# Score products of 512 columns and finer handovers in a two-layer transformer kernel

**Profile.** One profiled execution on the slowest core, in us unless ns is written; L12 is line 12 of the kernel. 1 busy time (PEld: TensorE's weight loads), 2 busy tenths in 40 slices (PEclk: granted clock), 3 DMA queues, 4 the chain that ended last, 5 costly groups with the idle time before them and its releaser, 6 DMA issues.

```text
span 288.8 us, 5580 instructions; the slowest of 8 cores (286.2 to 288.8 us)
## 1 busy us (share of the span) xinstructions
PE 248.3 (86%) x2003; PEld 199.0 (69%) x2003; DVE 178.5 (62%) x387; ACT 150.8 (52%) x295; POOL 99.5 (34%) x87
## 2 busy tenths in 40 slices
PE   0338979799999998987999997689999998988895
PEld 0128866685665676767899986577777666878895
DVE  5155557976665887218584565987888874047351
ACT  6060742466775766663225173158888567570230
POOL 4300003969881932002202000969980001012120
PEclk9999999999999999999999999999999999999999
DMA  5975003233553103000000000046000000000101
GB/s 109 260 210 138 4 0 92 85 88 91 168 156 90 49 17 100 2 2 0 2 0 2 0 0 3 1 145 166 22 5 4 1 3 2 2 0 2 41 0 43
DMA packets 11594, 15.20 MB, mean 53 GB/s; under 512 B 3168, under 2 KB 8772, under 8 KB 11568
## 3 DMA queue, kind: packets, MB, share of 16 engines
q1 hardware_dynamic: 11568, 14.85, 18.8%
HBM read 14.12 MB, written 0.59 MB: 51 GB/s over the span
## 4 chain that ended last, share of the span: by engine, by line
PE 49%; issue 17%; DVE 12%; POOL 10%; DMA 5%; SPq 4%; ACT 3%; DVEq 0%; POOLq 0%; ACTq 0%
PE ps L580 15%; PE ps L769 6%; PE ps L704 5%; DVE mx L1064 5%; PE ps L723 5%; PE ps L686 4%; PE ps L623 4%; POOL w_fc L1202 3%; DMA probs<-L_cond_b_ada 3%; PE ps L665 3%; PE ps L581 2%; POOL w_stage L1198 2%; PE ps L666 2%; SPq L564 2%; PE ps L602 2%
## 5 line engine op out<-in xcount | busy, mean ns | idle before, releaser
L1064 DVE TENSOR_REDUCE mx<-ps 128x1 f32<-128x512 f32 x128 | 81.9, 684 | 20.4 <-PE ps L686 20.1
L892 ACT ACTIVATE probs<-ps 128x512 f32<-128x512 f32 x128 | 71.8, 598 | 37.1 <-PE ps L704 36.8
L704 PE MATMUL ps<-q_stack,k_stack 128*128 128x256 f32 x256 | 55.0, 304 | 2.4 <-DMA q_stack<-hid 2.4
L704 PEld LDWEIGHTS ps<-q_stack,k_stack 128*128 128x128 f32 x256 | 41.1, 189 | 17.6 <-issue 11.2
L686 PE MATMUL ps<-k_stack,q_stack 128*128 128x512 f32 x128 | 48.3, 403 | 0.0
L723 PE MATMUL ps<-probs,v_sb 128*32 128x256 f32 x512 | 34.3, 385 | 1.6 <-ACT probs L892 1.6
L580 PE MATMUL ps<-hpost,w_fc 128*128 128x256 f32 x216 | 31.8, 287 | 1.6 <-DVE hpost L1032 1.6
L580 PEld LDWEIGHTS ps<-hpost,w_fc 128*128 128x128 f32 x216 | 28.3, 190 | 4.6 <-DVE hpost L1032 3.0
L769 PE MATMUL ps<-w_fc,hid 128*128 128x288 f32 x216 | 30.4, 297 | 0.0
L1207 POOL TENSOR_TENSOR rstd<-veps,neghalf 128x2 f32<-128x2 f32 x8 | 5.6, 698 | 69.0 <-DVE veps L1009 69.0
L769 PEld LDWEIGHTS ps<-w_fc,hid 128*128 128x128 f32 x216 | 29.1, 188 | 0.0
(11 more groups left out here) (138 smaller groups left out, 399.8 us busy)
## 6 DMA issues: line engine op xcount, KB each, us to landing
w_stage<-L_cond_W_fc SPq DMA_DIRECT2D x4, 576.0 KB
w_stage<-L_cond_fc_w SPq DMA_DIRECT2D x4, 576.0 KB
uf<-L_cond_ada_w SPq DMA_DIRECT2D x3, 576.0 KB
probs<-L_cond_W_ada SPq DMA_DIRECT2D x2, 576.0 KB
q_stack<-hid SPq DMA_DIRECT2D x64, 2.0 KB
w_stage<-L_cond_W_qkv SPq DMA_DIRECT2D x2, 432.0 KB
residual<-x SPq DMA_DIRECT2D x2, 288.0 KB, 5.4
uf<-L_cond_W_ada SPq DMA_DIRECT2D x1, 576.0 KB
```

The costliest lines, as they stand in the source:

```text
L704: last = mm(ps[:, HALF * a:HALF * (a + 1)], k_stack[:, p, P * kt:P * (kt + 1)], q_stack[:, i, p, :], start=True, stop=True)
L892: fn(probs[:, n % 2, t % GROUP, :], ps[:, :], ACT.Exp, scale=SCALE).then_inc(free, 1)
L1064: v.tensor_reduce(mx[:, G % MX_RING, qt, 2 * pp + i:2 * pp + i + 1], ps[:, :], AX.X, ALU.max, negate=True).then_inc(free, 1)
```

**Old kernel.**

| | before |
|---|---|
| median of 3 runs | 290.43 us (289.72 to 290.61) |
| profiled execution: its own time | 290.68 us |
| its span, slowest core (all cores) | 288.8 us (286.2 to 288.8) |
| PE busy (matmul) | 248.3 us, 86% |
| DVE busy | 178.5 us, 62% |
| ACT busy | 150.8 us, 52% |
| POOL busy | 99.5 us, 34% |
| granted TensorE clock | 1.00 on every core |
| PE busy in 65 to 95 us (first attention) | 30.00 of 30 us |
| PE busy in 115 to 150 us (end of the first attention, MLP) | 31.22 of 35 us |
| PE busy in 160 to 190 us (start of the second layer) | 24.51 of 30 us |

**Task.**

```python
ada = silu(c) @ W_ada + b_ada            # six vectors of 288: shift, scale, gate for attention and MLP
h = layernorm(x) * (1 + scale_msa) + shift_msa
q, k, v = split(h @ W_qkv + b_qkv)       # 16 heads of 18
o = softmax(q @ k.T / sqrt(18)) @ v
x = x + gate_msa * (o @ W_proj + b_proj)
h = layernorm(x) * (1 + scale_mlp) + shift_mlp
x = x + gate_mlp * (gelu(h @ W_fc1 + b_fc1) @ W_fc2 + b_fc2)   # 288 -> 1152 -> 288
```

**Modification.**

`s2` makes one product of 512 columns (both heads of a pair, 256 queries each, for one tile of 128 keys) where it made two of 256 columns (one head, two key tiles); `pv` reads the probabilities in the new order. Unit 2 of `fc1` in the first half comes one step later, behind the last `s2`, and its copy and both `gelu` steps one step later too; unit 4 now comes before unit 3, between the last `pv` and the last `ot`, and unit 3 between that `ot` and `tro`. The layer norm raises its semaphore once for each tile of 128 tokens, and the transposes go by tile and wait for each. `mod` raises a semaphore after its first 128 channels, and `split` works through 128 channels at a time, high part and low part, with the tail of 32 channels last.

```diff
--- before.py
+++ after.py
@@ -148,10 +148,12 @@
           (7, ("x1", layer, 1)), (8, ("stats", 1, layer, 1)), (8, ("aggr", 1, layer, 0)), (10, ("ln", 1, layer, 0)),
           (14, ("tr", 1, layer, 0)), (15, ("mod", 1, layer, 0)), (17, ("split", 1, layer, 0))]
     for u in range(EARLY_FC1):
-        at += [(19 + 2 * u, ("fc1", layer, 0, u)), (20 + 2 * u, ("fc1_out", layer, 0, u))]
+
+        at += [(19 + 2 * u + u // 2, ("fc1", layer, 0, u)), (20 + 2 * u + u // 2, ("fc1_out", layer, 0, u))]
     end = NS - EARLY_AT
-    at += [(end, ("gelu", layer, c)) for c in range(2)]
-    at += [(end + 3, ("fc1", layer, 0, 3)), (end + 3, ("fc1_out", layer, 0, 3)), (end + 4, ("hsplit", layer, 0, 0))]
+    at += [(end + 1, ("gelu", layer, c)) for c in range(2)]
+    at += [(end + 2, ("fc1", layer, 0, 4)), (end + 4, ("fc1_out", layer, 0, 4)), (end + 4, ("fc1", layer, 0, 3)),
+           (end + 5, ("fc1_out", layer, 0, 3)), (end + 5, ("hsplit", layer, 0, 0))]
     return [(EARLY_AT + t, step) for t, step in at]
 
 
@@ -160,8 +162,7 @@
     def fc2(tt, *chunks):
         return [("fc2", layer, tt, c) for c in chunks]
 
-    steps = [("fc1", layer, 0, 4), ("fc1_out", layer, 0, 4)]
-    steps += [("tro", layer, 1), ("hsplit", layer, 0, 1), ("tro_hi", layer, 1), ("tro_lo", layer, 1)]
+    steps = [("tro", layer, 1), ("hsplit", layer, 0, 1), ("tro_hi", layer, 1), ("tro_lo", layer, 1)]
     steps += fc2(0, 0) + [("proj", layer, 2), ("hsplit", layer, 0, 2), ("proj", layer, 3), ("x1", layer, 2)]
     steps += [("stats", 1, layer, 2), ("x1", layer, 3), ("stats", 1, layer, 3), ("aggr", 1, layer, 1)]
     steps += fc2(1, 0) + fc2(0, 1) + fc2(1, 1) + [("ln", 1, layer, 1), ("tr", 1, layer, 1)] + fc2(0, 2) + fc2(1, 2)
@@ -594,11 +595,12 @@
                 def __call__(self, k):
                     return self.tile[0:P if k < 4 else KT_TAIL, k, self.cols]
 
-            def transposes(src, main, tail):
+            def transposes(src, main, tail, ready, before):
 
                 ps, done = bank_to_fill(pe, *main)
-                for f in range(2):
-                    for i in range(HT):
+                for i in range(HT):
+                    pe.wait_ge(ready, before + i + 1)
+                    for f in range(2):
                         last = tr(ps[:, HALF * f + P * i:HALF * f + P * (i + 1)], src[:, i, P * f:P * (f + 1)], ident[:, :])
                 last.then_inc(done, 1)
                 ps, done = bank_to_fill(pe, *tail)
@@ -640,8 +642,7 @@
                     tr(ps[0:3 * TAIL, 2 * P:2 * P + n], ada_rows[0:n, 2 * P:CREP], ident[0:n, 0:n]).then_inc(done, 1)
                 elif kind == "tr":
                     n, layer, h = args
-                    pe.wait_ge(xn_ready[n], 2 * layer + h + 1)
-                    transposes(xn, ("tr_main",) + args, ("tr_tail",) + args)
+                    transposes(xn, ("tr_main",) + args, ("tr_tail",) + args, xn_ready[n], HT * (2 * layer + h))
                 elif kind == "qk":
                     layer, h, u = args
                     pe.wait_ge(lo_done[0], 2 * (2 * layer + h + 1))
@@ -693,17 +694,13 @@
                     last.then_inc(done, 1)
                 elif kind == "s2":
                     layer, t = args
-                    h, g, kk, j = t // 32, t // 8 % 4, t // 4 % 2, t % 4
-                    p, i = 2 * g + j // 2, j % 2
-                    if kk == 0 and i == 0:
+                    g, kk, pp, a = t // 8 % 4, t // 4 % 2, t // 2 % 2, t % 2
+                    p, kt = 2 * g + pp, 2 * kk + a
+                    if kk == 0 and a == 0:
                         G = group_no(layer, t // PER_GROUP)
                         pe.wait_ge(mx_in[2 * (G % MX_RING) + p % 2], 32 * (G // MX_RING + 1))
                     ps, done = bank_to_fill(pe, *step)
-                    for a in range(2):
-                        kt = 2 * kk + a
-                        last = mm(ps[:, HALF * a:HALF * (a + 1)], k_stack[:, p, P * kt:P * (kt + 1)],
-                                  q_stack[:, i, p, :], start=True, stop=True)
-                    last.then_inc(done, 1)
+                    mm(ps[:, :], k_stack[:, p, P * kt:P * (kt + 1)], q_stack[:, :, p, :], start=True, stop=True).then_inc(done, 1)
                 elif kind == "pv":
                     layer, n, a = args
                     g, kk = n // 2, n % 2
@@ -721,7 +718,7 @@
                     for j in range(GROUP):
                         c0 = VW * (GROUP * (g % GROUPS) + j)
                         last = mm(ps[32 * j:32 * (j + 1), 0:HALF], v_sb[:, 2 * kk + a, c0:c0 + 32],
-                                  probs[:, n % 2, j, HALF * a:HALF * (a + 1)],
+                                  probs[:, n % 2, j // 2 * 2 + a, HALF * (j % 2):HALF * (j % 2 + 1)],
                                   start=(kk == 0 and a == 0), stop=(kk == 1 and a == 1))
                     if a:
                         last.then_inc(bank_done[bank] if kk else pv_half, 1)
@@ -734,8 +731,7 @@
                     last.then_inc(done, 1)
                 elif kind == "tro":
                     layer, h = args
-                    pe.wait_ge(on_ready, 2 * layer + h + 1)
-                    transposes(on, ("tro_main",) + args, ("tro_tail",) + args)
+                    transposes(on, ("tro_main",) + args, ("tro_tail",) + args, on_ready, HT * (2 * layer + h))
                 elif kind == "proj":
                     layer, tt = args
                     taken_out(pe, "tro_main", layer, tt // HT)
@@ -829,10 +825,9 @@
                     else:
                         act.wait_ge(ada_step, 3 * (n + 1))
                     ps, free = bank_filled(act, "tr_main", n, layer, h)
-                    for f in range(2):
-                        last = fn(hf[:, f, :], ps[:, HALF * f:HALF * (f + 1)], ACT.Identity,
-                                  scale=mod_a[:, layer, n, f:f + 1], bias=mod_b[:, layer, n, f:f + 1])
-                    last.then_inc(free, 1)
+                    for f, done in enumerate((mod_done[n], free)):
+                        fn(hf[:, f, :], ps[:, HALF * f:HALF * (f + 1)], ACT.Identity,
+                           scale=mod_a[:, layer, n, f:f + 1], bias=mod_b[:, layer, n, f:f + 1]).then_inc(done, 1)
                     ps, free = bank_filled(act, "tr_tail", n, layer, h)
                     r = 3 * TAIL
                     fn(hf[0:r, 2, :], ps[0:r, 0:HALF], ACT.Identity,
@@ -949,7 +944,7 @@
                     last = v.tensor_scalar(xn[:, i, 2 * P:CREP].rearrange("p (r n) -> p r n", n=TAIL),
                                            src[:, i, None, 2 * P:C].to_broadcast([P, 3, TAIL]),
                                            avg[:, i, 0:1], rstd[:, n, i:i + 1], ALU.subtract, ALU.mult)
-                last.then_inc(xn_ready[n], 1)
+                    last.then_inc(xn_ready[n], 1)
 
             for step in STEPS:
                 kind, args = step[0], step[1:]
@@ -1012,8 +1007,7 @@
                 elif kind == "split":
                     n, layer, h = args
                     H = 2 * layer + h
-                    taken_out(dve, "tr_main", *args)
-                    taken_out(dve, "tr_tail", *args)
+                    dve.wait_ge(mod_done[n], H + 1)
                     if n == 0 and layer:
                         if h:
                             bank_filled(dve, "fc1", layer - 1, 1, PAIRS - 1)
@@ -1023,11 +1017,16 @@
                             for u in range(len(QK_UNITS)):
                                 bank_filled(dve, "qk", layer - 1, 0, u)
                     tile, whole, r = hact[1] if n else hact[h], hf, 3 * TAIL
-                    v.tensor_copy(tile[:, 0:2, :], whole[:, 0:2, :]).then_inc(hi_done[n], 1)
+                    for f in range(2):
+                        if f:
+                            taken_out(dve, "tr_main", *args)
+                        v.tensor_copy(tile[:, f, :], whole[:, f, :]).then_inc(hi_done[n], 1)
+                        dve.wait_ge(hi_done[n], 3 * H + f + 1)
+                        last = v.tensor_tensor(tile[:, 2 + f, :], whole[:, f, :], tile[:, f, :].bitcast(F32), ALU.subtract)
+                    last.then_inc(lo_done[n], 1)
+                    taken_out(dve, "tr_tail", *args)
                     v.tensor_copy(tile[0:r, 4, :], whole[0:r, 2, :]).then_inc(hi_done[n], 1)
-                    dve.wait_ge(hi_done[n], 2 * H + 1)
-                    v.tensor_tensor(tile[:, 2:4, :], whole[:, 0:2, :], tile[:, 0:2, :].bitcast(F32), ALU.subtract).then_inc(lo_done[n], 1)
-                    dve.wait_ge(hi_done[n], 2 * H + 2)
+                    dve.wait_ge(hi_done[n], 3 * H + 3)
                     mid = tile[TAIL:2 * TAIL, 4, :]
                     v.tensor_tensor(mid, whole[TAIL:2 * TAIL, 2, :], mid.bitcast(F32), ALU.subtract).then_inc(lo_done[n], 1)
                 elif kind == "qk_out":
@@ -1091,7 +1090,7 @@
                     if gg == GROUPS - 1:
                         taken_out(dve, "ot", layer, g)
```

(4 more changed lines are left out.)

**Outcome.** Change in run time: -1.8%.

The changed kernel takes 285.1 us (median of 4 runs, 284.61 to 285.14) where the kernel before takes 290.08 us (median of 4, 289.68 to 290.61). The ratio is 0.982, with a 95% interval of 0.980 to 0.984, so it is 5.0 us faster. The profiled execution took 285.14 us; its slowest core has a span of 283.4 us, and all cores lie between 281.4 and 283.4 us at a granted clock of 0.999 or 1.000. In the experiments, runs disturbed by a lower granted clock on one die are left out of times and ratios.

A forecast was written before the change was run, and what follows sets the result against it. The prediction took TensorE to bound the kernel in the attention, with gains where it waits at an attention's end and in the MLP. Terms summed to 4.2 to 4.7 us of 290.4; forecast 286.2 us, range 283.0 to 289.3 us.

The forecast's parts named there:

- The wide score products: Attention: 512-column score products give almost nothing, since columns set the cost and the second weight load is hidden; 0 to 0.5 us.
- Unit 2 of fc1 behind the last score product: End of each attention: fills the last product with v's wait for the last exponential; 1.4 us of 1.6 us over both layers.
- Unit 3 between the two groups of transposes: After the attention: hides part of the normalization of its output; 0.4 us for each layer, 0.8 us.
- Splitting by 128 channels: Modulation to fc1, second half: early split takes about 0.9 us off, covering the 0.8 us wait in each layer; 1.4 us.
- The same at the start of both layers: Start of both layers: the same shorter chain from the modulation gives about 0.6 us.
- The way to no gain: Later gelu and splits make fc2 wait, VectorE's extra instructions delay maxima, waits only move: 290.6 us; chance of same 0.11.

The follow-up runs named there:

- finer hand-over alone: Kernel before with only layer norm semaphore and transposes by tile, modulation and split by 128 channels: 287.75 us, ratio 0.994 (0.992 to 0.996).

**Why the prediction was right, and where its terms were off.**

The forecast was 286.2 us, from a sum of 4.2 to 4.7 us; the kernel took 285.1 us, 5.0 us less than before.

The main cause of the measured gain is that TensorE, which was busy without a gap in the first attention (30.00 of 30 us from 65 to 95 us), waits less at the end of each attention, and that is mostly the new order of the fc1 units and of the first split. With the new order alone, the kernel took 287.4 us against 289.6 us, and by the distances between TensorE's instructions it was 2.8 us shorter, of 5.1 us in all. The finer hand-over alone gave 1.9 us (287.75 us), 1.7 us by the distances, and the wide score products about 0.5 us. In the changed kernel TensorE's waits from the last product with v to fc1 of the second half are 1.3 us in the first layer (0.24 us of it inside the transposes of the tokens); they were 3.3 us.

- *The wide score products give 0 to 0.5 us, because the columns set the cost.* Right, at the upper end. In the changed kernel a product of 512 columns takes 0.23 to 0.24 us from start to start, and two of 256 columns took 0.23 us; the line's busy time went from 55.0 to 54.5 us although its weight loads fell from 41.1 to 23.6 us. With the narrow products put back in the changed kernel it took 285.7 us instead of 285.1 us, with overlapping intervals, and the two attentions were 0.5 us longer by the trace. The Trainium skill ("TensorE: Matmul & The Clock Gate", Back-to-back issue gap) gives the isolated gap of one matmul of N columns at full clock as N/2.4 + 2.5 ns; by that formula a wide product saves only the fixed 2.5 ns, an estimated 0.3 us for the 128 of them, and the 0.5 us of the traces are of that size. For a stream of weight loads and matmuls of 512 columns the same section has about 131 ns for each matmul; the 230 to 240 ns of this trace do not agree with it, and they are what counts here.
- *Unit 2 of fc1 behind the last score product fills the wait of the last product with v, 1.4 us.* Right in mechanism, and the wait went to zero from 1.6 us. But moved alone, it made the kernel only 1.0 us shorter by the trace (289.2 us measured against 289.6 us): TensorE then waited 1.24 us for the attention's output instead of 0.88 us. The wait is worth its length only because the other half of the order clears what stands behind it.
- *Unit 3 between the two groups of transposes hides part of the output's normalization, 0.8 us.* Too small, and the mechanism was not the whole of it. Units 3 and 4 with the first split moved alone gave 1.1 us by the trace (288.6 us against 289.8 us), and the wait of 0.88 us in each layer for the normalized output was gone altogether. What I had not read from the diff is that the step of the first split moved behind the normalization on VectorE. Before, TensorE had delivered by 130.71 us and the normalization began at 131.56 us, behind a cast and a subtraction of 0.56 and 0.96 us; with the new order it starts 0.04 us behind TensorE's delivery. As long as those two stood ahead of it, no place of units 3 and 4 could have made it start earlier. This is read from the timelines: no run moved the split without the units, so how the gain divides between the two is not shown. In return the third split of the gelu's output ran into GpSimd's subtraction, its cast took 1.05 us instead of 0.56 us, and TensorE's wait for the normalized tokens grew from 0.28 to 0.77 us in each layer, which left 0.57 us in each.
- *Splitting by 128 channels takes 0.9 us off the chain from the modulation to fc1, and so the whole wait of 0.8 us in each layer.* This was the term that was mis-sized. With the channel-wise split alone the chain went from 3.30 us to 2.72 us, 0.58 us less: the first cast starts 0.60 us instead of 1.57 us behind the modulation, but VectorE then needs 2.06 us for its six instructions where four took 1.68 us. The wait of fc1 fell from 1.6 to 0.5 us, not to zero, and in the full change, where the first cast is slowed by GpSimd, to 0.7 us. Against the 1.4 us counted for the two layers stand 1.2 us by the distances with the channels alone and 1.1 us with the whole hand-over.
- *The same at the start of both layers, 0.6 us.* Right, and a little more: 0.34 us at the first and 0.43 us at the second.
- *The way to no gain, that gelu and splits one step later make fc2 wait and the waits only move.* A part of this came, and did not take the gain back: fc2 waits 0.4 us in both layers together where it had no wait, the wait for the normalized tokens grew with the new order, and the finer hand-over alone made the two attentions 0.17 us longer. That the first split comes later was a part of the gain, not a cost.
- *The transposes by tile*, for which the forecast had no term, gave nothing behind the attention in the old order (17.01 us from the last product with v to fc1 with them, 16.97 us without) and 0.2 us at the start of the second layer.

That the sum came as near as it did is partly luck. By the distances the new order gave 2.8 us where the two terms for it were 2.2 us, and the split behind the attention 1.1 to 1.2 us where 1.4 us were counted: mistakes of opposite sign, and in the larger of them VectorE's queue had a part, which the forecast did not name.

**What to carry to other kernels.**

When one engine is the bound through most of a kernel, add up its waits, and for each ask both what work could be put in front of it and what stands ahead of the awaited instruction in the queue of the engine that it waits for; here a wait of 0.88 us stood behind 0.85 us of other work in that queue. A filled wait is worth its length only if the next wait does not grow by it, so moves of this kind are to be tried together, and the instructions that they shift are to be looked at again for what they now run beside. Cutting a step in two for an earlier start costs a fixed time for each further instruction: here a cast and a subtraction more took 0.38 us from the 0.97 us won at the start.

**What the runs showed of the hardware.**

- A cast on VectorE takes longer while GpSimd works on a large SBUF addition or subtraction. The cast of 128x256 took 0.44 us against 0.29 us, and in the changed kernel the casts of 128x768 at the split took 0.55 us when free and 1.11 us when the third one fell on GpSimd's subtraction. Over the eight kernels and their cores, 640 such casts of 128x768 that met no GpSimd instruction took 0.55 to 0.56 us, and all 128 that met its subtraction ended 0.41 to 0.42 us behind it, whether they had begun 1.13 us or 1.67 us after its start. The timeline of the changed kernel on core 2:

```profile
128.90 0.56 DVE L1122 CAST hid<-uf 128x768 fp32r<-128x768 f32 x1
...
129.53 1.83 POOL L1219 TENSOR_TENSOR hid<-uf,hid 128x768 fp32r<-128x768 f32 x1 [16.84 <-DVE hid L1122]
...
130.67 1.11 DVE L1122 CAST hid<-uf 128x768 fp32r<-128x768 f32 x1
```

  The second cast shown starts while GpSimd is still at work (until 131.36 us) and ends at 131.78 us, 0.42 us behind it. The Trainium skill ("SBUF — State Buffer", Who interferes with whom) says that a cast on VectorE can enter a mode that needs the port pair shared with GpSimd, and that the one that comes second is blocked until the first is done. The traces agree in that the cast ends at a fixed distance behind GpSimd's instruction, however early it began; the distance is 0.14 us less than the cast's own length.
- Distances between instructions, as medians of 8 cores, agreed within 0.05 us between kernels wherever the work was the same (the stretch from fc1 to the next layer was 15.50 us in all eight), while the runs of one kernel spread over 0.5 to 1.8 us.
